# One strided reduction in place of five elementwise maxima over 25 gathered rows

## The diff under test

The five maxima of a tile, each over a smaller range of slots than the last, become one reduction. It reads the 25 slots of one feature with a step of 256 floats (1024 bytes) between them, then goes on to the next feature, and writes `agg` directly. It no longer writes into `near`, and the semaphore between the five is gone.

```diff
-        mx_step = sem("mx_step")
...
             def maximum(s, t):
                 dve.wait_ge(near_in[t % 2], 16 * S * (2 * s + t // 2 + 1))
-                rows = near[:, t % 2, :, :]
-                folds = [(0, 12, 13), (0, 6, 7), (0, 3, 4), (0, 2, 2)]
-                for n, (lo, count, other) in enumerate(folds):
-                    nc.vector.tensor_tensor(rows[:, lo:count, :], rows[:, lo:count, :],
-                                            rows[:, other:other + count, :], ALU.max).then_inc(mx_step, 1)
-                    dve.wait_ge(mx_step, n + 1)
-                nc.vector.tensor_tensor(agg[:, :], rows[:, 0, :], rows[:, 1, :], ALU.max).then_inc(agg_made, 1)
-                dve.sem_clear(mx_step)
+                nc.vector.tensor_reduce(agg[:, :], near[:, t % 2, :, :].rearrange("p k c -> p c k"), AX.X, ALU.max
+                                        ).then_inc(agg_made, 1)
```

## The computation

```python
h = jnp.maximum(_layernorm(x, axis=-1), 0.0)
# layer 0, S = 25 slots, adj: (8, 2048, 2048)
vals, idx = jax.lax.top_k(jnp.where(adj != 0, -arange(N), -inf), S)
feats = where(vals > -inf, h[idx], -inf)              # (8, 2048, 25, 256)
agg = feats.max(axis=2)
agg = where(degree <= S, maximum(agg, 0.0), agg)
x = x + relu(concatenate([h, agg]) @ W0 + b0)
# layer 1: masked softmax attention over all 2048 nodes
hidden = h2 @ W1.T                                    # h2: relu(layernorm(x))
attn = leaky_relu(a1[:, None] + a2[None, :])          # masked by adj, softmax
x = x + attn @ hidden + bias
```

## Baseline

| part of the profile | value |
|---|---|
| profiled execution | 5830.89 us, span 5829.1 us |
| busy share PE / DVE / ACT / POOL | 47% / 50% / 25% / 57% |
| chain that ended last: unknown queue / DVE / PE / issue | 31% / 29% / 17% / 12% |
| POOL: 3200 indirect gathers | 3308.7 us busy, 1034 ns mean |
| POOL idle before a gather, ended by `agg` | 1285.7 us in 56 waits |
| DVE, the maxima (L821 and L824) | 865.9 and 54.5 us busy |
| DVE idle before L909, ended by "remote" | 1779.9 us |
| DVE maximum of 1536 elements a partition | 1758 ns mean |

### Its profile

One profiled execution on the slowest core, in us unless ns is written; L12 is line 12 of the kernel. 1 busy time (PEld: TensorE's weight loads), 2 busy tenths in 40 slices (PEclk: granted clock), 3 DMA queues, 4 the chain that ended last, 5 costly groups with the idle time before them and its releaser, 6 DMA issues.

```text
span 5829.1 us, 39197 instructions
## 1 busy us (share of the span) xinstructions
PE 2765.5 (47%) x10076; PEld 1784.7 (31%) x10076; DVE 2923.6 (50%) x6428; ACT 1469.5 (25%) x1490; POOL 3308.9 (57%) x3204
## 2 busy tenths in 40 slices
PE   1222344545444454445454444545445545436469
PEld 0111133323233233323233222323323323324346
DVE  4444454446544555445464454644445544446455
ACT  3111221223222222122231222321222212223124
POOL 5677745655556565555655566555656556565530
PEclk6555566667666666666666666766666666666679
DMA  7444433444334443334543444433444334443330
GB/s 255 145 156 152 143 121 122 148 159 155 123 122 138 153 161 127 124 128 151 167 138 114 135 144 165 152 118 118 146 157 159 128 123 139 134 162 124 117 103 26
DMA packets 228380, 809.25 MB, mean 139 GB/s; under 512 B 59461, under 2 KB 60362, under 8 KB 207818
## 3 DMA queue, kind: packets, MB, share of 16 engines
q0 software_dynamic: 153600, 419.64, 24.0%
q1 hardware_dynamic: 56298, 321.92, 15.1%
q10 hardware_dynamic: 18432, 67.12, 2.9%
HBM read 690.99 MB, written 119.54 MB: 139 GB/s over the span
## 4 chain that ended last, share of the span: by engine, by line
another core or an unknown queue 31%; DVE 29%; PE 17%; issue 12%; POOL 4%; ACT 4%; DVEq 2%; DMA 1%; ACTq 0%; SPq 0%; POOLq 0%
DVE near L821 10%; PE acc L1293 6%; POOL near L459 4%; DVE top L750 4%; PE bank L1234 3%; DVE key L756 3%; DVE wgt L909 3%; DVE lin L843 2%; DVEq L859 2%; PE bank L1215 1%; PE bank L1250 1%; PE acc L1256 1%; DVE stat L698 1%; PE pen L1282 1%
## 5 line engine op out<-in xcount | busy, mean ns | idle before, releaser
L459 POOL DMA_INDIRECT near<-table_dram,idx x3200 | 3308.7, 1034 | 2304.4 <-DVE agg L824 1285.7
L1293 PE MATMUL acc<-hid,wgt 128*128 (+1 forms) x4096 | 1191.8, 444 | 385.0 <-issue 351.3
L909 DVE SCALAR_TENSOR_TENSOR wgt<-pen,a_slope,lin 128x512 f32<-128x512 f32 x512 | 364.7, 745 | 1908.6 <-remote 1779.9
L1293 PEld LDWEIGHTS acc<-hid,wgt 128*128 128x128 f32 x4096 | 895.6, 224 | 584.5 <-issue 433.2
L821 DVE TENSOR_TENSOR near<-near 128x3072 f32<-128x3072 f32 (+3 forms) x512 | 865.9, 1691 | 148.1 <-DMA near<-table_dram,idx 76.7
L539 ACT ACTIVATE lin<-a_b,a_rise 128x512 f32<-128x512 f32 x468 | 320.3, 718 | 2044.7 <-DVE wgt L909 1707.5
L1279 PE MATMUL pen<-m_r,ones_b 3*128 3x512 bf16 x468 | 218.8, 468 | 1158.9 <-DVE wgt L909 913.0
L1234 PE MATMUL bank<-w_sb,h_t 128*128 128x256 f32 x1024 | 446.1, 612 | 267.9 <-issue 145.5
L506 ACT ACTIVATE nm_t<-adj_i,big_c 128x2048 bf16<-128x2048 int32 x128 | 497.9, 3939 | 4.4 <-DMA adj_i<-in_adj_dram 4.4
L1279 PEld LDWEIGHTS pen<-m_r,ones_b 3*128 3x128 bf16 x468 | 44.7, 96 | 1293.5 <-DVE wgt L909 973.5
L1234 PEld LDWEIGHTS bank<-w_sb,h_t 128*128 128x128 f32 x1024 | 304.1, 311 | 370.2 <-issue 283.2
(11 more groups left out here) (143 smaller groups left out, 2261.5 us busy)
## 6 DMA issues: line engine op xcount, KB each, us to landing
adj_i<-in_adj_dram SPq DMA_DIRECT2D x128, 1024.0 KB
nmask_dram<-nm_t ACTq DMA_DIRECT2D x128, 512.0 KB
nm_q<-nmask_dram SPq DMA_DIRECT2D x29, 2048.0 KB
near<-table_dram,idx POOLq DMA_INDIRECT x3200
h_q<-table_dram SPq DMA_DIRECT2D x32, 512.0 KB
x_q<-in_x_dram SPq DMA_DIRECT2D x32, 512.0 KB
xmid_dram<-x_q SPq DMA_DIRECT2D x32, 512.0 KB
o_q<-xmid_dram SPq DMA_DIRECT2D x32, 512.0 KB, 3.6
```

The lines of the kernel that those rows point to most:

```text
L459: pool.indirect_dma_start(out=near[:, t % 2, k, :], out_offset=None, in_=table, in_offset=bass.IndirectOffsetOnAxis(ap=idx[:, t, k:k + 1], ...
L909: nc.vector.scalar_tensor_tensor(wgt[:, c % 2, i * QR:(i + 1) * QR], pen[:, i, :], a2_slope[:, j:j + 1], lin[:, i, :], ALU.add, ALU.add).t ...
L1293: mm = nc.tensor.matmul(acc[:, t, 0:C + 1], wgt[:, c % 2, i * QR + t * P:i * QR + (t + 1) * P], hid[:, bass.ds(batch * NJ + j, 1), 0:C + 1 ...
```

## Timing with the edit

The kernel now needs 13.1% more time.

With the change the kernel takes 6580.22 us, the median of 10 runs (6573.39 to 6615.23), against 5822.24 us for the one before in the same comparison: a ratio of 1.131, interval 1.129 to 1.134, or 758 us more. The forecast was 5590 us.

A forecast was written before the change was run, and what follows sets the result against it. GpSimd's gathers and VectorE's maxima were taken to bound the steady loop by turns. A shorter reduction (32 us) and unheld gathers (215 us) were to take about 245 us off 5832.7, giving 5590 us, range 5540 to 5870.

The forecast's parts named there:

- The step of the sum that put the reduction at 6.8 us a tile: VectorE's reduction of 6400 elements at the maxima's 1.04 ns each; two a step on the path save 32 us in all.
- The strided reads of 16 elements that were offered as a hint: Trace reads 1040 bytes apart took 184 and 212 ns against 175 contiguous; called too short to settle the stride's cost.
- That a reduction of one input would not hold GpSimd: Gathers beside the reduction would stay undisturbed, at 0.94 us instead of 3.98 beside maxima reading two SBUF inputs.
- 215 us of the freed gathers: GpSimd's gathers: of 285 us held over 3200 gathers, the part taken as gain on the path.
- the sum of 5590 us: Whole kernel: 32 us from the reduction plus 215 from GpSimd, about 245 us off 5832.7.
- The prediction's strongest case for a slowdown: Each strided element costs two of the maxima's: reduction 13.4 us, kernel near 5990 us; chance of over 0.5% slower 0.22.
- That two of a step's four maxima stood in GpSimd's waits: Steady loop: GpSimd waits for agg after three tiles of gathers and after one more; the other two maxima run beside gathers.

## Looking back

### Why the prediction was wrong

- The main cause of the slowdown is twofold, and each part was shown by taking it away from the changed kernel (6580.2 us). Reading the same 6400 elements in memory order (another output, the same work) took 6117.7 us: the step of 1024 bytes between reads costs 462 us. Keeping the strided reduction and letting GpSimd pause for it took 6094.4 us: the missing breaks in the gathers cost 486 us. With both edits it was 5887.6, beside 5814.2 for the kernel before on the same chip, so 73 us remain. The two effects overlap: where the other is already taken away, the step costs some 207 us and the missing breaks 230.
- The step of the sum that put the reduction at 6.8 us a tile, 0.5 less than the five maxima, was mis-sized: it took 10.97 us, 1.71 ns an element. The rate of 1.04 ns an element was right for contiguous data, as the reduction in memory order took 6.82 us. The strided reads of 16 elements that were offered as a hint say nothing: after the change the same two instructions took 182 and 167 ns against 175 for the contiguous one, no sign of a cost. The Trainium skill, "SBUF — State Buffer", section "Door 1: The DMA port swizzle", says that each access that crosses to a new 16-byte line pays a penalty. By that rule every element here pays, and the measured 10.97 against 6.82 us agrees with its direction; the run gives the size, a factor of 1.6.
- That a reduction of one input would not hold GpSimd, would not make its gathers longer, was right. One gather had taken 3.98 us beside the maxima instead of 0.94; with the reduction the mean fell from 1034 to 958 ns. The Trainium skill, "GPSIMD Engine Reference", section "1. Specifications", has GpSimd's SBUF interfaces shared with VectorE, with contention from VectorE instructions that have two SBUF inputs, and both traces agree.
- The step that failed in kind was to book 215 us of the freed gathers as a gain on the path. With the reduction as short as hoped (6.82 us) and the gathers as free as hoped (960 ns), which is what the sum of 5590 us was for, the kernel took 6117.7 us, 528 more. The freed gathers followed each other without a break, and within some 27 us VectorE, ScalarE and TensorE came to a stop that lasted until the run of gathers ended. In the kernel before, this stop came after the second tile's maximum in a step of four tiles, now before it. So GpSimd had no free buffer after 50 gathers, where it had gone on to 75, and waited some 30 us once more in every step. A pause of GpSimd before the stop was enough to move it: with the strided reduction kept and two pauses a step added (4.83 and 3.15 us in the step looked at), the kernel fell from 6580.2 to 6094.4 us.
- The prediction gave no cause to VectorE's idle time of 1779.9 us ended by "remote", nor to the unidentified 31% of the chain of the kernel before, and its sum has no term for either. VectorE's long stretches there, mostly some 20 us in a run of 25 gathers and 31 to 42 us in one of 75, are the same stop. Where traced back it ends at a signal of TensorE: after the change the matmuls whose records end at 3015.47 us raised their semaphore at 3053.25, 2.1 us after the last gather ended.
- The prediction's strongest case for a slowdown, that strided reads cost more, was right in its direction, but it priced the reduction at 13.4 us and the kernel at 5990 us. The reduction took 10.97 us, less than that, and the kernel was still 590 us above that figure: this case too booked 7 us a step as won on GpSimd and knew of no third wait.
- That two of a step's four maxima stood in GpSimd's waits was right for the kernel before. The forecast kept that number, and after the change it is three: the waits ended by `agg` rose from 56 to 94.

### What to carry to other kernels

A reduction that walks a tile across its rows is to be priced at its strided rate, here 1.6 times the contiguous one; folding with contiguous two-input maxima was cheaper although it used five instructions. An engine that "holds" another can be keeping time for the rest: before a hold is booked as gain, look in the trace at what the other engines do in the stretches without one. Where a long train of indirect DMAs leaves all other engines idle with an unknown releaser, a short pause in the train, put ahead of the place where the others stop, is worth a trial. A releaser that the profile can't name is worth looking up among the times at which semaphores were raised: here it was TensorE.

### What was not expected of the hardware

- Beside uninterrupted indirect gathers, one in 1.25 us, the other engines stop, in the kernels before and after the change mostly 14 to 27 us into a run of 25 or 50, and mostly go on 3 to 7 us after the last gather; the DMA engines are only 37% busy meanwhile. The figure is no constant: in the kernel with pauses the stop began 7 to 35 us behind the second pause. A pause of 4.83 us was enough to carry ScalarE and VectorE past the place of a 43.53 us stop.
- What is late in the stop is a signal of TensorE. ScalarE's instruction behind the 16 projection matmuls starts at most 0.2 us after their modelled end in nearly every step of the kernels with holds or pauses, and 26 to 41 us after it in nearly every step of the two kernels whose gathers run free, strided (28 of 32 steps) or in memory order (29 of 32). Why TensorE's signals wait for the gathers to end stays open. The profile lists 49 packets of instructions for the changed kernel and none between 1000 and 5400 us, so a loading of code doesn't show there; no run isolates the cause.
- The penalty of the stride is not a whole factor: 1.71 ns against 1.07 ns an element, for 6400 as for 3328 elements (1.73 ns).
